# Turns and projections ahead of the row-maxima pieces in a causal attention

### What does this kernel compute?

```python
scores = jnp.einsum('bqhd,bkhd->bhqk', q, k) * scale
causal = jnp.tril(jnp.ones((S, S), dtype=bool))
scores = jnp.where(causal[None, None], scores, jnp.finfo(scores.dtype).min)
probs = jax.nn.softmax(scores, axis=-1)
attn = jnp.einsum('bhqk,bkhd->bqhd', probs, v).reshape(B, S, NH * HD)
x = x + jnp.einsum('bso,ho->bsh', attn, wo)
```

### Which lines change?

In every round but the first, the events of BESIDE move from behind the step's second group of pieces to between the first group of scores and its pieces. The three engines that take part and the rotation of the banks follow the same order; ScalarE's copy of the first half's sums (`sums2_out(J, 0)`, step 6) moves to behind the first exponential.

```diff
@@ ring
-            for use in [piece[0] for piece in maxima_beside(J, step)] + BESIDE.get((J, step), []):
+            some = [piece[0] for piece in maxima_beside(J, step)]
+            for use in BESIDE.get((J, step), []) + some if J else some + BESIDE.get((J, step), []):
                 where[use] = k % 3
@@ ScalarE
                         act.activation(PX[step % 4][:, 2 * hh:2 * hh + 2, off:CH], SC[:, n % 2, :, off:CH],
                                        ACT.Exp, scale=HD ** -0.5).then_inc(s["exp2"], 1)
-                    for kind, n, c in BESIDE.get((J, step), []):
-                        beside(kind, n, c)
+                        if J and step == 6 and hh == 0:
+                            sums2_out(J, 0)
+                        if hh == (0 if J else 1):
+                            for kind, n, c in BESIDE.get((J, step), []):
+                                beside(kind, n, c)
                     if J and step == 2:
                         sums2_out(J - 1, 1)
-                    if step == 6:
+                    if J == 0 and step == 6:
                         sums2_out(J, 0)
@@ VectorE
                 for step in range(FSTEPS):
+                    if J:
+                        for kind, n, c in BESIDE.get((J, step), []):
+                            beside(kind, n, c)
                     reduce_pieces(maxima_beside(J, step))
@@
-                    for kind, n, c in BESIDE.get((J, step), []):
-                        beside(kind, n, c)
+                    if J == 0:
+                        for kind, n, c in BESIDE.get((J, step), []):
+                            beside(kind, n, c)
@@ TensorE
                         ins.then_inc(s["main2"], 1)
+                        if J and hh == 0:
+                            for event in BESIDE.get((J, step), []):
+                                claim(event)
+                                beside(*event)
                         half = (len(some) + 1) // 2
                         max_pieces(some[half:] if hh else some[:half])
-                    for event in BESIDE.get((J, step), []):
-                        claim(event)
-                        beside(*event)
+                    if J == 0:
+                        for event in BESIDE.get((J, step), []):
+                            claim(event)
+                            beside(*event)
```

### What did one profiled run look like?

How to read it: one execution, slowest core, us unless ns; L and a number is a source line. 1 busy time by engine, 2 the same in 40 slices (tenths; PEclk the granted TensorE clock), 3 DMA queues, 4 the chain that set the end, 5 groups by cost and what they waited for, 6 DMA issues and landing times.

```text
span 1231.2 us, 18329 instructions
## 1 busy us (share of the span) xinstructions
PE 1162.8 (94%) x6824; PEld 667.6 (54%) x6824; DVE 775.6 (63%) x1386; ACT 602.6 (49%) x874; POOL 623.3 (51%) x457
## 2 busy tenths in 40 slices
PE   5899999999999999999999978899999998999997
PEld 3444544445444454544544434556656654688886
DVE  6666666566656566665566545777776776256655
ACT  2255555444655445654456522466666656443221
POOL 1388887777988778977789951122221112100000
PEclk9699999999999999999999969999999999999999
DMA  6000000000000000000000000000000000000000
GB/s 195 1 1 1 1 1 1 1 1 2 1 1 1 1 2 1 2 1 1 1 1 1 1 1 1 1 1 2 1 1 1 2 1 1 1 1 1 18 1 18
DMA packets 9336, 8.36 MB, mean 7 GB/s; under 512 B 3104, under 2 KB 8736, under 8 KB 8992
## 3 DMA queue, kind: packets, MB, share of 16 engines
q1 hardware_dynamic: 9248, 7.19, 1.9%
HBM read 6.01 MB, written 1.05 MB: 6 GB/s over the span
## 4 chain that ended last, share of the span: by engine, by line
PE 83%; DVE 6%; issue 5%; POOL 3%; ACT 3%; DMA 0%; SPq 0%; ACTq 0%; DVEq 0%; POOLq 0%
PE SC L1333 18%; PE PV L1344 18%; PE MX L1307 6%; PE PV L1575 6%; PE SC L1601 5%; PE MX L1650 5%; POOL TS L433 3%; PE MX L1427 3%; PE XP L1290 3%; PE XP L1351 3%; PE SC L1638 2%; PE SC L1640 2%; PE SC L1639 2%; PE XP L1223 2%; DVE M L954 2%
## 5 line engine op out<-in xcount | busy, mean ns | idle before, releaser
L433 POOL TENSOR_TENSOR TS<-TS,P 128x1024 f32<-128x1024 f32 x192 | 457.1, 2381 | 83.1 <-ACT P L543 61.7
L874 DVE TENSOR_REDUCE MC<-MX 128x2 f32<-128x1024 f32 x246 | 301.3, 1225 | 166.9 <-PE MX L1307 163.4
L543 ACT ACTIVATE P<-SC 128x1024 f32<-128x1024 f32 x256 | 249.2, 1023 | 201.6 <-PE SC L1333 198.9
L1344 PE MATMUL PV<-P,V 128*64 128x512 f32 x1024 | 246.4, 602 | 0.0
L1333 PE MATMUL SC<-QHL,KK 64*128 64x512 f32 x1024 | 165.3, 400 | 0.0
L447 POOL TENSOR_SCALAR_AFFINE_SELECT P<-P 128x256 f32<-128x256 f32 x64 | 26.4, 412 | 215.0 <-ACT P L701 215.0
L1344 PEld LDWEIGHTS PV<-P,V 128*64 128x64 f32 x1024 | 64.8, 136 | 118.3 <-issue 90.5
L701 ACT ACTIVATE P<-SC 128x1024 f32<-128x1024 f32 (+1 forms) x96 | 88.4, 953 | 67.9 <-PE SC L1601 67.7
L1333 PEld LDWEIGHTS SC<-QHL,KK 64*128 64x128 f32 x1024 | 94.3, 186 | 42.6 <-issue 24.8
L1307 PE MATMUL MX<-KK,QHL 64*128 64x512 f32 x492 | 112.6, 453 | 4.4 <-DVE MC L874 3.5
L430 POOL TENSOR_TENSOR TS<-P 128x1024 f32<-128x1024 f32 x32 | 75.8, 2368 | 68.1 <-ACT P L543 68.1
(11 more groups left out here) (280 smaller groups left out, 1703.4 us busy)
## 6 DMA issues: line engine op xcount, KB each, us to landing
W13T<-in_L_ffn_w SPq DMA_DIRECT2D x1, 2048.0 KB, 8.2
X<-in_L_attn_x SPq DMA_DIRECT2D x2, 512.0 KB, 6.0
W2T<-in_L_ffn_w SPq DMA_DIRECT2D x1, 1024.0 KB, 9.9
MWB<-MR SPq DMA_DIRECT2D x64, 2.0 KB
out<-AT SPq DMA_DIRECT2D x4, 256.0 KB, 2.4
wqs<-in_L_attn_Wq SPq DMA_DIRECT2D x1, 512.0 KB, 4.0
wos<-in_L_attn_Wo SPq DMA_DIRECT2D x1, 512.0 KB, 6.2
AT<-in_L_wmod SPq DMA_DIRECT2D x1, 384.0 KB, 4.6
```

The source lines that it names most:

```text
L433: pool.tensor_tensor(TS[:, U % 2, :], TS[:, U % 2, :], buf1(kt), ALU.add).then_inc(s["sum"], 1)
L543: act.activation(buf1(kt), SCW[:, kt % 2, :], ACT.Exp, scale=DK ** -0.5).then_inc(s["exp"], 1)
L874: dve.tensor_reduce(MC[:, i % 2, :, i // 2], place(T, i), AX_X, ALU.max).then_inc(s["mred"], 1)
L1344: ins = mm(PV[64 * h:64 * h + 64, :], V1[b][:, kt, :], buf1(kt)[:, h * CH:(h + 1) * CH], start=(kt == 0), stop=(kt == NT - 1))
```

### What were the times without the change?

| | before |
|---|---|
| median of three runs | 1234.05 us |
| profiled execution, its own time | 1232.93 us |
| its span in the profile | 1231.2 us |
| TensorE (PE) busy | 1162.8 us (94%) |
| VectorE (DVE) busy | 775.6 us (63%) |
| ScalarE (ACT) busy | 602.6 us (49%) |
| GpSimd (POOL) busy | 623.3 us (51%) |
| PE busy in 880 to 900 us / 900 to 920 us | 18.49 us / 19.96 us |
| DVE busy in the same | 16.22 us / 14.40 us |
| ACT busy in the same | 13.54 us / 12.59 us |

### What was predicted before the run?

TensorE was taken to bound the second attention, with no work removed. Losses of about 2.3 us per head over six heads gave 14 us, less 2 us for slack: about 12 us slower, 1246 us, range 1238 to 1255.

### What happened to the run time?

New time over old: 1.0213, so slower.

The changed kernel takes 1260.3 us (median of four runs, 1256.41 to 1263.53) against 1234.03 us before: ratio 1.0213, interval 1.019 to 1.0237. It is slower by 26 us. The profiled execution took 1256.41 us, with a span of 1254.7 us against 1231.2 us; the mean granted clock of TensorE was 0.973 in both profiles, so these 23.5 us are not the clock's. The other three runs after, at 1258.85 to 1263.53 us, had 0.965 to 0.970.

What follows compares the result with a forecast made beforehand.

Steps and rivals of the forecast that it cites:

- steps 6 and 7: Turn of the sums in step 6: TensorE idles for exponential and copy, weighting starts near 7.3 us, not 6.0; 1.3 us per head.
- step 3: Narrow scores leave nothing to hide ScalarE's copy of the sums; the turn would wait about 0.8 us more.
- a small rest: Turns at the head of steps 0, 2, 4 and 8 push VectorE's maxima back: about 0.1 us lost each.
- gave 2 us back: Taken off the 14 us over six heads, for slack that VectorE finds elsewhere; leaves about 12 us.
- all other events: Beyond steps 6 and 3, only turns in steps 0, 2, 4 and 8 were priced: bank free, about 0.1 us lost each.
- The rival in the forecast: Bank waits at turns vanish, earlier copy frees the weighting, pieces fill gaps: 1229 us; chance of over 0.3% faster 0.06.

### Why was the prediction wrong?

The forecast was 1246 us (1238 to 1255), slower by 12 us; measured were 1260.3 us, slower by 26. The direction was right and the sum less than half of it. The forecast added up 1.3 us per round for steps 6 and 7, 0.8 us for step 3 and a small rest to 2.3 us, took six rounds, 14 us, and gave 2 us back. Against this the runs show 15.6 us and not 12.6 for the turn of the sums, 10.8 us and not 1.4 for all other events, and nothing given back: 3, 9.4 and 2 us, which make up the 14 us that were missing.

**The main cause.** (A round is what the forecast calls a head; in rounds 1 to 6 TensorE also computes pieces, the scores of which VectorE takes the next round's row maxima.) The turn of the weighted sums was moved to directly behind a step's first scores. It needs ScalarE's copy of the sums, and that copy stood behind an exponential of 1.02 us which itself waits for these scores. So scores, exponential, copy and turn became one serial chain, and TensorE had nothing to do beneath it; before, the pieces and the second scores lay there. With the whole new order kept and the copy alone taken ahead of the exponential, the kernel took 1241.2 us, and 18 of the 26 us were gone (14.3 us between the two profiled executions), about half of them out of the 7.8 us that the kernel before already waited for this copy. With this turn alone moved and all other events left at the step's end, the kernel took 1248.4 us, 15.6 us above the one before: that is its share of the 26 us. In its trace 4.2 us lie in steps 2 to 3 and 13.2 in steps 6 to 7, of which 2.4 go with stretches of lower clock. The Trainium skill, "TensorE: Matmul & The Clock Gate" (specification table, queue depth), calls ScalarE's queue strict FIFO; the trace agrees: the weightings that the copy needs ended at 905.79 us, but it started at 907.41, as the exponential that had started at 906.49 (1.02 us) came to its end.

**Steps 6 and 7: forecast 1.3 us per round, measured 1.75 in rounds 1 to 3** (10.5 us over six rounds: rounds 4 to 6, where other events stand beside them or the stacking is missing, lost 1.0, 3.1 and 1.1, the 3.1 with a lower clock). The forecast saw the idle gap and the chain through VectorE's division and five reductions to the eighth piece, and put the weighting 7.3 us behind the step's start. The trace of round 3 has 7.7 us. The term left out is VectorE's stacking of the next queries, which stands among the pieces between steps 6 and 7: 0.61 us, from 911.70 to 912.31 us. Before, it lay beneath TensorE's wait and turn and cost nothing. The forecast fell only 0.4 us short because two of its terms were too large: the reductions started 3.5 us behind the step's start and not 3.7, and five of them took 3.1 us and not 3.4, as one starts 0.60 us behind the last.

**Steps 2 and 3: forecast 0.8 us per round for the turn of the sums, measured 1.3 for both steps** (7.7 us over six rounds). The wait of the sums' turn was sized about rightly: alone it costs 0.7 us. What was missed is the turn of the queries in step 2. The forecast said that in steps 0, 2, 4 and 8 the turn would find its bank free and lose 0.1 us. It does find the bank free, but it also needs the queries that VectorE stacks at the end of step 1, and TensorE waited 0.62 us for them. With the query turns alone moved, steps 2 to 3 lost 0.61 us in every round.

**All other events: about 0.1 us each in the forecast.** This is the step that failed most, together with the 2 us that it gave back for slack. Four turns at 0.1 us in six rounds are 2.4 us, and the sum took in only half of that: 1.3, 0.8 and 4 x 0.1 are 2.5 us per round, not 2.3. With everything moved but the turn of the sums, the kernel lost 10.8 us. Half of it (5.6 us, the kernel with the query turns alone moved) came with the query turns: the wait of step 2, and pieces that waited 0.2 to 0.3 us for a bank whose copy now stands behind an exponential. The other half (5.2 us, with stretches of lower clock in it) came with the events that hang on chains across ScalarE and VectorE (turned keys, turns behind the norm and their split, projections), which the forecast did not price at all. Three banks in rotation mean that the third piece behind an event needs its bank again, and ahead of the pieces that comes while the second engine still reads it: a wait of up to 1.3 us for the split behind the norm and of 0.8 us for the turned keys. Nothing was given back: over rounds 1 to 6 the only pair of steps that got faster in sum, 0 and 1 by 1.6 us, owes 1.4 of it to round 1, where the kernel before had a stretch at a lower clock.

**The rival in the forecast** (the bank waits at the turns vanish, 1229 us) did name something real, but there was little to win. The list of waits before has three events that waited for VectorE to free a bank or a value, 0.2, 0.2 and 0.4 us in all; the first two are gone, the third still shows 0.3 us, and pieces now wait instead, 2.5 us for VectorE's maxima and 3.1 us for ScalarE's copies of turned queries. The copy of the sums did end earlier, 2.2 us behind the start of step 6 and not 3.3, but the weighting then stood behind VectorE's maxima until 913.05 us. The Trainium skill, "Perfetto Trace Analysis" (Matmuls), advises rotating independent groups through banks, so that the reading of one lies beneath the next group's matmuls. The runs here show where three banks were too few for that: behind an exponential or a chain of two engines the reader was not through in time, and pieces waited 0.2 to 1.3 us.

**A part of the 26 us goes with the clock.** The profiled execution, at the same mean granted clock as before (0.973), was 23.5 us slower. The other three runs after had a mean granted clock of 0.965 to 0.970 and were 2.4 to 7.1 us above it. Whether the new waits bring this about is open and was not tested: in the kernel with the turn of the sums alone moved the clock was down right around a 1.7 us wait, but stretches of lower clock stand in round 0 too, where nothing was moved, and in the kernel before.

### What carries over to other kernels?

Ahead of moving an operation forward on the bounding engine, list everything that it waits for and where that stands in the other engine's order; an event that looks short can put a whole exponential and a copy in series with the engine that bounds. If it has to move, move its producer first: here taking the copy ahead of the exponential was worth 14 to 18 us, and even so the new order stayed 8.4 us slower than the old one. And price every event by its own chain, not by a common small figure: what reads the bank, behind what that reader stands, and how many uses later the bank is wanted.

### What did the runs show of the hardware?

The granted clock of TensorE fell in short stretches, at places that differ from kernel to kernel: 760 to 770 us had 0.72 in the kernel after and 1.00 in the one before, and 800 to 810 us had 1.00 and 0.83. In the kernel with the turn of the sums alone ahead it was 0.75 from 826 to 832 us, a mean of the two levels of 1.2 and 2.4 GHz, around a 1.72 us wait; there the four transposes of the sums took 1.08 us, not 0.63, and the two steps 1.3 us more than the same steps of the next round. Such a stretch did not follow each wait of that length: round 3 of the changed kernel had 1.69 us and stayed at 1.00. Nor did each such stretch need a wait: in the kernel before the clock was 0.50 from 984 to 988 us with TensorE busy for all 4.00 us; what it did before the clock fell, from 980.48 to 982.96 us, were 22 matmuls of 8 columns each, without a gap.
